# Head attentions: one fp32r score product from packed high and low parts that go through scratch in HBM

**Profile.** The page is one execution under the profiler, slowest core; times in us unless marked ns, Lnnn a source line. Parts: engine busy times, 40 slices in busy tenths (PEclk is TensorE's granted clock), DMA queues, the critical chain, the costliest instruction groups (busy, mean ns, idle before and its releaser), DMA issues. The chain is left out here.

```text
span 1558.6 us, 28993 instructions
## 1 busy us (share of the span) xinstructions
PE 1388.7 (89%) x9586; PEld 1122.7 (72%) x9587; DVE 683.5 (44%) x2234; ACT 659.6 (42%) x1482; POOL 505.7 (32%) x563
## 2 busy tenths in 40 slices
PE   4999987999999999989997989985757999888898
PEld 3566765789999997657775889973544777666787
DVE  4666733400000003557762500006753655347885
ACT  3255543144444442226663344433343444435452
POOL 4355541022222221032322012214416753423530
PEclk9799997999999999969998999995979999999899
DMA  8500005546556664000000936631033886210000
GB/s 282 170 2 1 2 2 165 173 155 210 195 196 208 193 204 133 8 14 15 15 15 12 303 116 201 202 125 51 0 134 103 278 262 203 81 54 1 1 28 27
DMA packets 114273, 176.92 MB, mean 114 GB/s; under 512 B 20571, under 2 KB 90861, under 8 KB 113529
## 3 DMA queue, kind: packets, MB, share of 16 engines
q1 hardware_dynamic: 103999, 147.40, 29.7%
q0 software_dynamic: 10176, 28.24, 5.1%
HBM read 136.21 MB, written 39.35 MB: 113 GB/s over the span
## 5 line engine op out<-in xcount | busy, mean ns | idle before, releaser
L1442 ACT ACTIVATE kT<-ps,b_sb 128x128 f32<-128x128 f32 x312 | 114.5, 367 | 155.9 <-PE ps L1557 134.7
L718 ACT ACTIVATE wbuf<-ps 128x512 f32<-128x512 f32 (+1 forms) x256 | 123.6, 543 | 86.6 <-PE ps L963 86.2
L1557 PEld LDWEIGHTS ps<-qT,wbuf 128*128 128x128 f32 x1248 | 145.4, 192 | 3.9 <-issue 1.9
L1557 PE MATMUL ps<-qT,wbuf 128*128 128x128 f32 x1248 | 145.7, 275 | 1.7 <-issue 1.7
L1567 PE MATMUL ps<-L0f_second,kT 128*128 x624 | 141.1, 379 | 0.0
L277 POOL TENSOR_TENSOR sm<-sm,mhalf 128x4 f32<-128x4 f32 (+1 forms) x40 | 43.2, 1079 | 259.8 <-DVE sm L272 259.8
L1567 PEld LDWEIGHTS ps<-L0f_second,kT 128*128 128x128 f32 x624 | 115.6, 190 | 14.0
L963 PE MATMUL ps<-nmT_r,sel_r 32*128 32x256 f32 (+1 forms) x512 | 111.5, 432 | 0.0
L765 DVE CUSTOM_DVE_ANT_0 ps<-ps,ts 128x128 f32<-128x128 f32 (+1 forms) x256 | 83.1, 389 | 45.8 <-PE ps L939 45.6
L768 DVE TENSOR_REDUCE nmax<-ps 128x2 f32<-128x512 f32 x128 | 80.5, 682 | 33.0 <-PE ps L939 32.7
L1385 POOL DMA_INDIRECT qT<-expert_rows,rowt x39 | 38.0, 974 | 149.7 <-PE ps L1546 106.5
(11 more groups left out here) (458 smaller groups left out, 3152.6 us busy)
## 6 DMA issues: line engine op xcount, KB each, us to landing
wbuf<-in_L_w SPq DMA_DIRECT2D x66, 1024.0 KB, 10.1
tree_rows<-rt SPq DMA_DIRECT2D x3, 3151.0 KB, 23.0
prob<-tree_rows SPq DMA_DIRECT2D x69, 137.0 KB
tree_outputs<-probT SPq DMA_DIRECT2D x69, 128.0 KB
L0f_second<-in_L_w SPq DMA_DIRECT2D x8, 1024.0 KB, 9.2
ts<-in_L_b SPq DMA_DIRECT2D x58, 128.0 KB, 2.9
wbuf<-in_L_rec SPq DMA_DIRECT2D x3, 2048.0 KB, 9.6
expert_rows<-vbuf SPq DMA_DIRECT2D x2, 2048.0 KB, 14.0
```

The costliest lines, as they stand in the source:

```text
L718: act.activation(PT[:, k, :, q0:], ps[:, a_bank("ST", b, k), :].rearrange("p (h s) -> p h s", h=2)[:, :, q0:], ACT.Exp, scale=scale).then_ ...
L1442: act.activation(hs[:, f, :], hidden(f), func, bias=b1_sb[:, v, f:f + 1]).then_inc(h_in, 1)
L1557: ins = pe.matmul(hidden(f), first[v][:, kk, f * P:(f + 1) * P], xgT[:, kk, :], start=(kk == 0), stop=(kk == KD - 1))
```

**Old kernel.**

- time, median of 3 runs: 1557.47 us
- span of the profiled execution: 1558.6 us
- TensorE, VectorE, ScalarE, GpSimd busy in the whole span: 1388.7, 683.5, 659.6, 505.7 us
- first attention, 137 to 180 us (43 us): TensorE, VectorE, ScalarE, GpSimd busy: 42.99, 29.97, 22.07, 24.57 us
- second attention, 715 to 755 us (40 us): the same: 39.09, 31.48, 24.50, 14.81 us
- granted TensorE clock in these two stretches: 1.00, 1.00
- share of the DMA engines' time and rate, 38 to 52 us (the zero stores of `during_attn0`): 1.01, 309 GB/s
- the same, 137 to 180 us and 715 to 755 us: 0.01, 2 GB/s and 0.05, 15 GB/s

**Computes.**

```
x += tanh(g0) * attn0(layernorm(x), ctx, ctx)      # causal mask, biases on q, k, v and out
x += tanh(g)  * L0 experts(layernorm(x))
x += tanh(g1) * attn1(ctx, ctx, layernorm(x))      # no mask; one 16x16 weight shared by all heads
...
attn: energy = q_h k_h^T * scale; softmax over keys; out = p v_h; out @ Wo + bo
```

**Patch.** Keys and queries are split into a part that fp32r holds (`hi`) and the rest (`lo`), stored to scratch in HBM, and read back so that a head's contraction rows hold hi, lo, hi of the queries against hi, hi, lo of the keys, 48 rows a head, two heads at a time in the row halves 0 and 64. Two more rows hold the parts of minus the maximum (through scratch too), against ones. Each score is then one fp32r product of 48 or 50 rows. Maxima and exponentials take two PSUM banks at a time. `LAG` grows from 10 to 14 and keys and queries are made 18 and 15 units ahead. The zero stores are spread over three batches, and the first expert's weights are loaded at the end of the attention instead of before it.

```diff
-            qTb = [qT, stage]
-            kmb = [hbuf[:, i * 2048:(i + 1) * 2048].rearrange("p (e g s) -> p e g s", e=2, g=KD) for i in range(2)]
+            Qr, Kr = ([room(b, i) for b in range(4)] for i in range(2))
+            hi_r = rounded("kT", 0, KD * BLK).rearrange("p (m t) -> p m t", m=KD)
+            lo_r = rounded("probT", 1024, KD * BLK).rearrange("p (m t) -> p m t", m=KD)
...
-            UNITS, LAG = 8, 10
-            if not causal_l:
-                AT = {"K0": -6, "K1": -6, "Q0": -4, "Q1": -4, "NMT": 8, "V": 12, "AV0": 16, "AV1": 20,
-                      "TOK0": 22, "TOK1": 22, "BACK": 24, "WO": 26, "LNT": 32}
...
+            UNITS, LAG = 8, 14
+            AT = {"K": -18, "Q": -15, "NMT": 9, "V": 11, "AV0": 20, "AV1": 24, "TOK": 26, "BACK": 29, "WO": 31, "LNT": 37}
...
             def d_bank(*key):
-                return d_no[key] % 4
+                return d_no[key] % 2 * 2
 
             def a_bank(*key):
-                return 4 + a_no[key] % 4
+                return 4 + a_no[key] % 2 * 2
...
+                    def keep(blk, src, first, signal):
+                        for i in range(2):
+                            for u in range(2):
+                                sp.dma_start(plane(2 * blk + u, first + i).rearrange("p (m t) -> p m t", m=KD),
+                                             src[i][:, :, u * SEQ:(u + 1) * SEQ]).then_inc(signal, 16)
+
+                    def spread(b):
+                        blk = b // 2
+                        sp.wait_ge(k_out, 64 * (blk + 1))
+                        sp.wait_ge(q_out, 64 * (blk + 1))
+                        sp.wait_ge(ones_in, 1)
+                        if b >= 4:
+                            sp.wait_ge(a_full, a_no["ST", b - 4, 7] + 1)
+                        for dst, order in ((Kf[b % 4], (2, 2, 3)), (Qf[b % 4], (0, 1, 0))):
+                            for r, i in enumerate(order):
+                                src = plane(b, i).rearrange("(pp s i) x -> s i pp x", s=2, i=HD)
+                                for s in range(2):
+                                    first = 64 * s + HD * r
+                                    sp.dma_start(dst[first:first + HD].rearrange("p q m t -> p q (m t)"), src[s]).then_inc(qk_in[b], 16)
+
+                    def keep_maxima(b):
+                        sp.wait_ge(a_free, a_no["NMT", b] + 1)
+                        sp.dma_start(maxima(b), nmT[0:2 * H, b % 2, :]).then_inc(nm_kept, 16)
+
+                    def spread_maxima(b):
+                        sp.wait_ge(nm_kept, 16 * (b + 1))
+                        src = maxima(b).rearrange("(part s x) t -> s part (x t)", part=2, s=2)
+                        for s in range(2):
+                            row = 64 * s + 3 * HD
+                            sp.dma_start(Qf[b % 4][row:row + 2].rearrange("p q m t -> p (q m t)"), src[s]).then_inc(nm_out, 16)
...
+                    def keep_block(blk):
+                        sp.wait_ge(k_lo, blk + 1)
+                        keep(blk, (hi_f, lo_f), 2, k_out)
+                        sp.wait_ge(q_lo, blk + 1)
+                        keep(blk, (hi_f, lo_f), 0, q_out)
+
+                    keep_block(0)
+                    spread(0)
+                    spread(1)
                     if l == 1:
...
+                        load_values(0)
+                    keep_block(1)
+                    spread(2)
+                    for b in range(NBATCH):
+                        if b % 2 and b + 3 < NBATCH:
+                            keep_block((b + 3) // 2)
+                        keep_maxima(b)
+                        spread_maxima(b)
+                        if b + 3 < NBATCH:
+                            spread(b + 3)
+                        if l == 1 and b + 1 < NBATCH:
+                            load_values(b + 1)
+                        between(sp, b, lambda: sp.wait_ge(a_full, a_no["ST", 5, 7] + 1))
...
+                    def keep_queries(b):
+                        act.wait_ge(a_full, a_no["Q", b] + 1)
+
+                        act.wait_ge(k_out, 64 * (b // 2 + 1))
+                        bank = a_bank("Q", b)
+                        for m in range(KD):
+                            bias = col("L0_bq", m) if l == 0 else 0.0
+                            ins = act.activation(hi_r[:, m, :], ps[:, bank + m, :], ACT.Identity, bias=bias)
+                        ins.then_inc(a_free, 1)
...
+                        act.activation(PT[:, 4 * j:4 * j + 4, q0:], ps[:, bank:bank + 2, :].rearrange("p s (e q) -> p (s e) q", e=2)[:, :, q0:],
                                        ACT.Exp, scale=scale).then_inc(a_free, 1)
...
-                            ins = dve.tensor_reduce(nmax[:, b % 2, qt, h:h + 2], bank[:, :, 0:keys(qt)], AXX, ALU.max, negate=True)
+                            ins = dve.tensor_reduce(mx, tiles, AXX, ALU.max, negate=True)
...
+                    def low_queries(b):
+                        dve.wait_ge(a_free, a_no["Q", b] + 1)
+                        bank = a_bank("Q", b)
+                        for m in range(KD):
+                            if l == 0:
+                                ins = dve.scalar_tensor_tensor(lo_r[:, m, :], ps[:, bank + m, :], col("L0_bq", m), hi_f[:, m, :], ALU.add, ALU.subtract)
+                            else:
+                                ins = dve.tensor_tensor(lo_r[:, m, :], ps[:, bank + m, :], hi_f[:, m, :], ALU.subtract)
+                        ins.then_inc(q_lo, 1)
...
                     def scores(b, j):
...
+                        if j == 0:
+                            pe.wait_ge(qk_in[b], 192)
+                        qt, cc = s_pair(j)
+                        kk = keys(qt)
+                        bank = d_ready("S", b, j)
+                        for e in range(2):
+                            c = 2 * cc + e
+                            for s in range(2):
+                                r = slice(64 * s, 64 * s + 3 * HD)
+                                ins = pe.matmul(ps[:, bank + s, e * SEQ:e * SEQ + kk], Qr[b % 4][r, c % 4, c // 4, qt * P:(qt + 1) * P],
+                                                Kr[b % 4][r, c % 4, c // 4, 0:kk], start=True, stop=True)
+                        ins.then_inc(d_full, 1)
 
                     def scores_T(b, j):
...
                         if j == 0:
-                            pe.wait_ge(a_free, a_no["NMT", b] + 1)
...
+                            pe.wait_ge(nm_out, 32 * (b + 1))
+                        g, kt, cc = st_pair(j)
+                        q0 = first_q(kt)
+                        bank = a_ready("ST", b, j)
                         for e in range(2):
...
+                            c = 2 * cc + e
+                            for s in range(2):
+                                r = slice(64 * s, 64 * s + 3 * HD + 2)
+                                ins = pe.matmul(ps[:, bank + s, e * SEQ + q0:(e + 1) * SEQ], Kr[b % 4][r, c % 4, c // 4, kt * P:(kt + 1) * P],
+                                                Qr[b % 4][r, c % 4, c // 4, q0:], start=True, stop=True)
+                        ins.then_inc(a_full, 1)
...
-        def during_attn0(sp):
+        ZERO_PARTS = 4
+
+        def during_attn0(sp, b, weights_free):
...
+            if 1 <= b <= TREES:
+                for i in range(ZERO_PARTS):
...
+            if b == NBATCH - 1:
+                weights_free()
+                load_expert(sp, 0, a["L0_w1"][E0 - 1], a["L0_w2"][E0 - 1])
```

More of the change, by code:

```diff
@@ L186, in decoder_kernel @@
         xnT_r, ctxT_r = (rounded(x, 0, KD * T).rearrange("p (k t) -> p k t", k=KD) for x in ("xnT", "ctxT"))
-        nm_r = rounded("nm", 0, 2 * 8 * H).rearrange("p (t a h) -> p t a h", t=2, a=4)
+        nm_r = rounded("nm", 0, 4 * H).rearrange("p (t h) -> p t h", t=2)
         nm_f = nm_r.bitcast(F32)
-        nmT_r = [rounded("nmT", i * SEQ, SEQ) for i in range(2)]
-        sel_r = rounded("sel", 0, H)
         def rs(i, n):
@@ L497, in phase_heads @@
             v_in = psem(n + "v_in")
-            consts = psem(n + "consts")
             v_zero = psem(n + "v_zero")
-            km_in = psem(n + "km_in")
-            maxed = psem(n + "maxed")
+            ones_in = psem(n + "ones_in")
+            k_hi = psem(n + "k_hi")
+            k_lo, q_lo = psem(n + "k_lo"), psem(n + "q_lo")
+            k_out, q_out = psem(n + "k_out"), psem(n + "q_out")
+            qk_in = [psem(n + f"qk_in{b}") for b in range(NBATCH)]
+            nm_kept, nm_out = psem(n + "nm_kept"), psem(n + "nm_out")
             nm_hi = psem(n + "nm_hi")
@@ L527, in phase_heads, with maxima @@
+            def maxima(b):
+                return a["yg"][NBATCH * 1024 + b * 2 * H:NBATCH * 1024 + (b + 1) * 2 * H]
+            UNITS, LAG = 8, 14
+            AT = {"K": -18, "Q": -15, "NMT": 9, "V": 11, "AV0": 20, "AV1": 24, "TOK": 26, "BACK": 29, "WO": 31, "LNT": 37}
             LAST = (NBATCH - 1) * UNITS + AT["LNT"]
-            units = range(AT["K0"], LAST + 1)
+            units = range(AT["K"], LAST + 1)
```

(121 more changed lines are left out.)

189 lines of the change are left out of this document (83 added, 106 removed).

**Outcome.** Run time went up by 7.4%.

The changed kernel takes 1670.96 us (median of four runs, 1667.96 to 1675.9 us) against 1555.66 us for the kernel before in the same series: the ratio is 1.0738, with a 95% interval of 1.0707 to 1.0769. It is 115 us slower. The profiled execution has a span of 1665.7 us, 107.1 us more than the 1558.6 us of before.

The account below looks back on a forecast made before the run. TensorE was taken to set the pace, with VectorE becoming the limit in the second attention. Starts lose 41 us, later waits 14 us, faster products gain 36 us: 19 us slower, 1576 us, range 1540 to 1612 us.

Parts of the forecast that it names:

- 41 us lost at the two starts: Before the first maximum: key and query stores and read back, first maximum near 61 instead of 39.6 us, 695 instead of 675.5 us.
- 36 us gained: Score products of both attentions: faster fp32r products give 2 us a batch in the first, 2.5 us in the second.
- The sign: Whole kernel: forecast slower, 19 us, with chance 0.58; faster by over 0.5% 0.25, within 0.5% 0.17.
- I put these at 14 us together: Attentions: block 1's keys behind two spreads, VectorE's in-order query-split wait, zero stores before block 3's keys, lag longer by four units.
- the longer lag: Attentions: the lag grows by four units; a cost inside the 14 us, with no size of its own.
- 8 us for the read: Start, before the first score: reading back 1.5 MB of split keys and queries takes 8 us.
- 6 us were priced: Start, before the first score: each 1 MB store, keys then queries from one shared buffer, takes 6 us.
- The zero stores stand before block 3's keys: Transfer queue: zero stores go ahead of block 3's keys; a cost inside the 14 us, with no size of its own.
- the keys of the second pair of batches stand behind two reads: Transfer queue: block 1's keys wait behind two spreads; a cost inside the 14 us, with no size of its own.

**Why the prediction was wrong.**

The forecast was 1576 us, within 1540 to 1612 us: 41 us lost at the two starts, 14 us of later waits, 36 us gained by the faster score products, so 19 us slower. 1670.96 us was measured, 115 us slower. In what follows the score stretch of an attention runs from its first row maximum to its last, its start is what lies ahead of that, and the trip is the way of keys and queries to scratch in HBM and back.

**The main cause.** In both attentions the engines wait for the trip, which goes through one DMA queue and leaves from one split buffer. With the stores and reads of keys and queries left out, the score products reading places filled with ones, and splits, products, banks and the maxima's own trip kept, the kernel took 1557.2 us, level with the kernel before (ratio 0.9995, interval 0.9975 to 1.0015). The trip is worth 113.8 us, as much as the whole loss. In the prediction's own terms the profiles have 47 us for the starts, 80 us for the later waits and 20 us of gain: 47 + 80 - 20 = 107 us, the difference between the profiled spans. The sign was right for the reason given, since the starts alone cost more than the products gain.

**The step that failed: "I put these at 14 us together".** The prediction priced the start and gave all later waits for transfers, and the longer lag, 14 us. Against the kernel without the trip, the changed kernel's score stretches are 200.1 against 157.0 us and 157.7 against 120.8 us long: 80 us of waits inside the stretches. Each batch reads 1.5 MB and stores 1 MB. At the 145 and 344 GB/s that the trace of the changed kernel shows, that is 10.8 + 3 us of queue time in a batch of 17 to 20 us, and the first attention adds three groups of stores that zero other scratch. What must pass such a queue in order (the maxima's trip, the next block's keys, which hold ScalarE and through it VectorE) comes late. The load of the queue for each batch was never added up; only the first fill was. Load is not all of it: the DMA engines are busy only two thirds of the stretches, and in the first one the issue of transfers itself stands waiting 33.7 us for VectorE's query split, which waits for the queue's own stores, and 32.1 us for stored maxima to land. A second split buffer or a second queue was not run, so how the 80 us divide between load and these waits stays open.

**"8 us for the read".** The first read back was issued at 49.8 us, and the first score product ran at 62.7 us, so 13 us. The start cost 23.8 and 23.1 us, 47 us in all, where 41 us were forecast. That the two are so near is partly luck: the store of the first queries was out of the way in 4.8 us (45.0 to 49.8 us) where 6 us were priced, and even without the trip the starts came 8.4 and 7.0 us later than before, behind VectorE's fill of the key places and the splits. The price of the read came from loads that write all 128 partitions. These reads write 16 partitions each: with the same bytes laid on every third partition instead of adjacent ones, the rate rose from 145 to 197 GB/s and the kernel took 1640.2 us, 30.8 us less. The DMA engines were then busy only half of the stretches, and these were still 25 and 24 us longer than without the trip.

**"The zero stores stand before block 3's keys".** That was seen, and too small. With the zero stores moved behind the last read, the kernel took 1654.3 us, 16.7 us less, and the first attention's stretch fell from 200 to 177 us. That the keys of the second pair of batches stand behind two reads was named as well, but it is not a cause by itself: with their stores moved ahead of the second read the kernel took 1675.1 us, because the second batch's scores then waited 9.8 us for their read. The longer lag shows little where it should, at the end of an attention behind its last maximum: that was as long as before in the first one and 6 us longer in the second.

**"36 us gained".** That was 2 us a batch, 16 us, for the first attention and 2.5 us a batch, 20 us, for the second. Without the trip, the stretches are 3 and 17 us shorter than before. The 20 us do not show in the time, because the starts are 15 us later and the second attention's end is 5 us longer. So the second attention's part held, and the first one's did not. There the faster products are in part paid for by the clock: TensorE is busy 127.6 of 157 us instead of 159.7 of 160, it is granted 0.84 of full speed on average instead of 0.95, and the unchanged products that make the values take 613 ns instead of 387 ns. With every score product issued twice, that stretch was 1.6 us longer and those products were back at 453 ns. The Trainium skill, on the page "TensorE: Matmul & The Clock Gate", section "Part 1: The HAM clock gate", says that the lower of the clock's two levels is the default and activity releases the higher one. The trace agrees as far as the means of this stretch go: 0.95 before, 0.84 without the trip and 0.90 with the products doubled, with TensorE busy 159.7 of 160, 127.6 of 157 and 142.2 of 158 us. How much of the missing 13 us is the clock was not isolated, nor what else sets the pace there, when TensorE has waits and VectorE is busy 108 of 157 us; that products and maxima now have two places of two PSUM banks each, instead of four single banks, is a candidate that no run here tested.

What the runs leave open is how the 114 us divide exactly. Later zero stores (16.7 us) and a faster read (30.8 us) are shown one at a time; they were not run together. The stretches, and the 31 us by which the starts come later than without the trip, are read from one execution each, and a stretch whose code was the same differed by 6 us between two.

**What to carry to other kernels.**

Before a layout change is sent through HBM inside a pipelined stage, add up the queue time of one period (bytes by the rate of that very layout), list what must pass the same queue in order, and list what the queue itself waits for. Here 14 us of transfers in a period of 17 to 20 us, with waits in the queue between them, were enough to make small transfers late. A read that writes few adjacent partitions is not priced by a load of 128 partitions. And when TensorE sets the pace at the full clock, work taken from it can be worth less than its time, if the engine then waits and the clock falls.

**What the runs showed of the hardware.**

- The rate of the read back from HBM (128 KB each, in pieces of 2 KB) went with where its 16 SBUF partitions lie: 134 to 158 GB/s for adjacent ones, 197 GB/s with a step of 3, while stores from 128 partitions on the same queue went at 344 GB/s.
- The read with a step of 3 took longer to issue: 7.67 us for 12 instead of 5.51 us.
- More TensorE work cost next to nothing where it raised the granted clock: with 448 more recorded products in one stretch (1466 against 1018) the mean clock was 0.90 instead of 0.84, and the stretch 158.6 us instead of 157.0 us.
